# A two-layer decoder: the expert rows are summed on GpSimd one group ahead, and a row that is normed twice takes its statistics once

## What was changed

- GpSimd gets a function `gathered`, which sums the six rows of each token of the next group and adds `XR`, into an own buffer `xn`. It stands in GpSimd's program ahead of the last pair of a group's norms. VectorE then takes `xn` as it is; only for the first group does it still make the sum itself.
- The fetch of `yrows` is issued one group earlier, after the context of the group.
- For the row that is normed twice, the factor of the second norm is worked out from the variance of the first (`dve_twice`), and the twice normed row `o` is written ahead of the once normed `x`.
- The gains and shifts of the last block's two norms are no longer applied to rows on VectorE, but to columns by ScalarE, in its copies of the transposed rows out of PSUM.
- The warming matmuls ahead of the first norm of a group go from 16 to 4.

```diff
@@ -54,9 +54,9 @@
 
 MATS = ["s0q", "s0k", "s0v", "x0q", "x0k", "x0v", "x0o", "s1q", "s1k", "s1v", "x1q", "x1k", "x1v", "x1o",
         "rq", "rk", "rv", "rp", "ro"]
-COLS = ["s0q", "s0k", "x0q", "x0k", "x1q", "x1k"]
+COLS = ["s0q", "s0k", "x0q", "x0k", "x1q", "x1k", "g1", "b1", "g2", "b2"]
 KCOLS = ["x0", "x1"]
-ROWB = ["s0v", "x0v", "x0o", "x1v", "x1o", "g1", "b1", "g2", "b2"]
+ROWB = ["s0v", "x0v", "x0o", "x1v", "x1o"]
 CONST = {"ident": P, "tri": P, "head": HH, "ebase": E0, "slot": PAIRS, "kth": TOP0, "rbase": GT, "pe": P}
 
 
@@ -223,6 +223,7 @@
         yrows = sb("yrows", [P, GT * TOP0, D])
         src2 = sb("src2", [P, GT, D])
         acc = sb("acc", [P, GT, D])
+        xn = sb("xn", [P, GT, D])
         gate = sb("gate", [P, GT, E1])
         sel1 = sb("sel1", [P, GT, E1 + 4])
         rep1 = sb("rep1", [P, GT, E1 + 4])
@@ -632,9 +633,13 @@
 
         act = nc.scalar.activation
 
-        def act_xT(a, use, s, bk, dst=xT):
+        def act_xT(a, use, s, bk, dst=xT, affine=None):
             _, tk = mine(s)
             once(a, sem("xT_mm"), use, s)
+            if affine is not None:
+                act(dst[:, tk], bank(bk)[:, 0:SW], ACT.Identity, bias=bc["b" + affine], scale=bc["g" + affine])\
+                    .then_inc(sem("xT_ready"), 1)
+                return
             act(dst[:, tk], bank(bk)[:, 0:SW], ACT.Copy).then_inc(sem("xT_ready"), 1)
 
         def act_self(a, L, u, s):
@@ -720,14 +725,15 @@
             act_xT(a, use_xT(g, 1), s, c)
             yield
             yield from act_cross(a, X1, use_cross(g, 0), s)
-            act_xT(a, use_xT(g, 2), s, c)
+            act_xT(a, use_xT(g, 2), s, c, affine="1")
 
             for j in range(2):
-                act(ctx2[:, SB * s:SB * s + SB, j, :], bank(c)[:, 0:SW].rearrange("p (b k) -> p b k", b=SB), ACT.Copy)\
+                act(ctx2[:, SB * s:SB * s + SB, j, :], bank(c)[:, 0:SW].rearrange("p (b k) -> p b k", b=SB), ACT.Identity,
+                    bias=bc["b1"], scale=bc["g1"])\
                     .then_inc(sem("ctx_self"), 1)
             yield
             yield from act_cross(a, R1, use_cross(g, 1), s, rel=g)
-            act_xT(a, use_xT(g, 3), s, c, xT2)
+            act_xT(a, use_xT(g, 3), s, c, xT2, affine="2")
             yield
             once(a, F1("lg_mm"), g, s)
             tl, _ = mine(s)
@@ -831,7 +837,7 @@
             def asked(self, n):
                 return self.g * self.per + (n + 1)
 
-        def dve_ln(ch, done, s, src, dst, gain=None, shift=None):
+        def dve_ln(ch, done, s, src, dst):
 
             tl, _ = mine(s)
             n = ch.ask()
@@ -849,11 +855,37 @@
             for t in range(ST):
                 i = ST * s + t
                 last = V.tensor_scalar(dst[:, i, :], src[:, i, :], mv[:, slot, t, 0:1], rstd[:, slot, t:t + 1], ALU.subtract, ALU.mult)
-            if gain is not None:
-                yield from ch.step(last)
-                yield from ch.step(V.tensor_tensor(dst[:, tl, :], dst[:, tl, :], bcast(gain, 1, ST), ALU.mult))
-                last = V.tensor_tensor(dst[:, tl, :], dst[:, tl, :], bcast(shift, 1, ST), ALU.add)
             last.then_inc(done, 1)
+
+        def dve_twice(ch, g, s):
+
+            n = ch.ask()
+            slot = n % RING
+            for t in range(ST):
+                last = V.bn_stats(stats[:, ST * s + t, :], x[:, ST * s + t, :])
+            yield from ch.step(last, apart=True)
+            for t in range(ST):
+                last = V.bn_aggr(mv[:, slot, t, :], stats[:, ST * s + t, :])
+            yield from ch.step(last)
+            V.tensor_scalar(ve[:, slot, :], mv[:, slot, :, 1], 1.0 + EPS, EPS * EPS, ALU.mult, ALU.add).then_inc(sem("ve_ready"), 1)
+            yield "step"
+
+            first = ch.ask()
+            V.tensor_scalar(ve[:, first % RING, :], mv[:, slot, :, 1], EPS, None, ALU.add).then_inc(sem("ve_ready"), 1)
+            ch.eng.wait_ge(sem("rstd_ready"), ch.asked(n))
+            for t in range(ST):
+                i = ST * s + t
+                last = V.tensor_scalar(o[:, i, :], x[:, i, :], mv[:, slot, t, 0:1], rstd[:, slot, t:t + 1], ALU.subtract, ALU.mult)
+            last.then_inc(X1("ln_ready"), 1)
+            yield "step"
+
+            once(ch.eng, X1("ln_ready"), use_cross(g, 0), s)
+            ch.eng.wait_ge(sem("rstd_ready"), ch.asked(first))
+            for t in range(ST):
+                i = ST * s + t
+                last = V.tensor_scalar(x[:, i, :], x[:, i, :], mv[:, slot, t, 0:1], rstd[:, first % RING, t:t + 1],
+                                       ALU.subtract, ALU.mult)
+            last.then_inc(sem("x1_done"), 1)
 
         def dve_self(d, ch, L, u, s, src):
             ba, bb, bcc, bd = banks(s)
@@ -1022,15 +1054,18 @@
             once(d, R0("z_mm"), g, s)
             V.tensor_tensor(XR[:, bass.ds(g * GT + ST * s, ST), :], tiles(bb), x[:, tl, :], ALU.add).then_inc(R0("xr_done"), 1)
 
-        def dve_second(d, ch, g, s):
+        def dve_second(d, ch, g, s, ahead=True):
             bd = banks(s)[3]
             tl, tk = mine(s)
 
-            d.wait_ge(sem(f"y_in{s}"), g * 16 + 16)
-            yield from ch.step(V.tensor_reduce(x[:, tl, :], yrows[:, TOP0 * tl.start:TOP0 * tl.stop, :].rearrange("p (t k) d -> p t d k", t=ST), AX.X, ALU.add))
-            d.sem_inc(sem("y_used"), 1)
-            yield from ch.step(V.tensor_tensor(x[:, tl, :], x[:, tl, :], XR[:, bass.ds(g * GT + ST * s, ST), :], ALU.add))
-            yield from dve_ln(ch, N1("ln_ready"), s, x, x)
+            if ahead:
+                d.wait_ge(sem("sum_ready"), g * 2 + (s - 1))
+            else:
+                d.wait_ge(sem(f"y_in{s}"), 16)
+                yield from ch.step(V.tensor_reduce(xn[:, tl, :], yrows[:, TOP0 * tl.start:TOP0 * tl.stop, :].rearrange("p (t k) d -> p t d k", t=ST), AX.X, ALU.add))
+                d.sem_inc(sem("y_used"), 1)
+                yield from ch.step(V.tensor_tensor(xn[:, tl, :], xn[:, tl, :], XR[:, tl, :], ALU.add))
+            yield from dve_ln(ch, N1("ln_ready"), s, xn, x)
             yield
             yield
             yield from dve_self(d, ch, S1, use_self(g), s, x)
@@ -1038,18 +1073,16 @@
 
             def finish(proj):
                 yield from ch.step(V.tensor_tensor(x[:, tl, :], proj, x[:, tl, :], ALU.add))
-                yield from dve_ln(ch, sem("x1_done"), s, x, x)
-
+                yield from dve_twice(ch, g, s)
+            yield from dve_cross(d, ch, X1, use_cross(g, 0), s, finish)
+            yield
+
+            def finish_rel(proj):
+
+                d.wait_ge(sem("out_done"), g * 16 + 16)
                 once(d, sem("x1_done"), g, s)
-                yield from dve_ln(ch, X1("ln_ready"), s, x, o, br["g1"], br["b1"])
-            yield from dve_cross(d, ch, X1, use_cross(g, 0), s, finish)
-            yield
-
-            def finish_rel(proj):
-
-                d.wait_ge(sem("out_done"), g * 16 + 16)
                 yield from ch.step(V.tensor_tensor(src2[:, tl, :], proj, x[:, tl, :], ALU.add))
-                yield from dve_ln(ch, R1("ln_ready"), s, src2, o, br["g2"], br["b2"])
+                yield from dve_ln(ch, R1("ln_ready"), s, src2, o)
 
                 yield from ch.step(V.tensor_tensor(acc[:, tl, :], x[:, tl, :], src2[:, tl, :], ALU.add))
             yield from dve_cross(d, ch, R1, use_cross(g, 1), s, finish_rel, rel=g)
@@ -1136,7 +1169,7 @@
 
             done = GROUPS * LN_FIRST
             ch = Chain(d, "v_chain_c", Norms(done))
-            alternate(lambda s: dve_second(d, ch, 0, s))
+            alternate(lambda s: dve_second(d, ch, 0, s, ahead=False))
             done += LN_SECOND
             with d.Fori(0, GROUPS - 1) as g:
                 norms = Norms(done, g, LN_SECOND + LN_MOE)
@@ -1214,19 +1247,22 @@
 
             made_v = made_rows.rearrange("(p n) d -> p n d", p=P)
             sp.wait_ge(sem("returned"), 16 * PAIRS)
-            for g in range(GROUPS):
-
-                sp.wait_ge(sem("y_used"), 2 * g + 2)
+            def products(g):
                 for s in range(STREAMS):
                     mine_k = slice(ST * s * TOP0, ST * (s + 1) * TOP0)
                     sp.dma_start(yrows[:, mine_k, :], made_v[:, (g * GT + ST * s) * TOP0:(g * GT + ST * (s + 1)) * TOP0, :])\
                       .then_inc(sem(f"y_in{s}"), 16)
+
+            products(0)
+            for g in range(GROUPS):
                 sp.wait_ge(R1("v_ready"), g * 8 + 4 * GROUPS)
                 context(g)
+                sp.wait_ge(sem("y_used"), 2 * g + 4)
                 if not g:
-                    sp.wait_ge(sem("y_used"), 4)
                     sp.dma_start(keys, io["keys"]).then_inc(sem("kv_in"), 16)
                     sp.dma_start(values, io["values"]).then_inc(sem("kv_in"), 16)
+                if g + 1 < GROUPS:
+                    products(g + 1)
 
                 for t in range(ST):
                     for s in range(STREAMS):
@@ -1283,9 +1319,25 @@
                 pool.wait_ge(sem("yb_ready"), n + 1)
```

(31 more changed lines are left out.)

## What the kernel has to compute

```python
x = _layernorm(x + self_attention_0(x))
x = _layernorm(x + cross_attention_0(x, ctx))
x = _layernorm(x + moe_0(x))        # 64 experts, 6 per token, plus a shared part: y + z
x = _layernorm(x + self_attention_1(x))
x = _layernorm(x + cross_attention_1(x, ctx))
x = _layernorm(x + _L1_ffn_ref(x))
```

```python
def _forward(src, ...):
    x = _layernorm(src, ln1_g, ln1_b)          # (x - m) * rsqrt(v + 1e-05) * g + b
    ...                                        # self-attention with relative positions
    src = src + attn_out
    x2 = _layernorm(src, ln2_g, ln2_b)
    sel = sigmoid(x2 @ sel_w)                  # the 4 largest of 32 become gates
    h = relu(einsum('bsd,edh->bseh', x2, keys))
    moe_out = einsum('bseh,ehd,bse->bsd', h, values, gate)
    return src + moe_out
```

## The kernel as it stood

| what | before |
|---|---|
| median of three runs | 1053.5 us (1052.45 to 1055.24) |
| the profiled execution's own time, and its span | 1055.79 us, 1054.0 us |
| busy: TensorE, VectorE, ScalarE, GpSimd | 81%, 57%, 34%, 16% of the span |
| first group of the second half | from 363 to 497 us |
| groups two, three and four | about 161, 165 and 166 us |
| experts of the last group | from 989 to 1054 us |
| chain that ended last, by engine | TensorE 53%, VectorE 27%, issue 8%, GpSimd 5%, ScalarE 4%, DMA 2% |

### Its profile

The page is one execution under the profiler, slowest core; times in us unless marked ns, Lnnn a source line. Parts: engine busy times, 40 slices in busy tenths (PEclk is TensorE's granted clock), DMA queues, the critical chain, the costliest instruction groups (busy, mean ns, idle before and its releaser), DMA issues.

```text
span 1054.0 us, 17458 instructions
## 1 busy us (share of the span) xinstructions
PE 853.2 (81%) x6244; PEld 543.5 (52%) x6244; DVE 601.9 (57%) x1896; ACT 361.5 (34%) x722; POOL 169.0 (16%) x196
## 2 busy tenths in 40 slices
PE   4777878778649388889779897889898788898997
PEld 3454545545337244435556554566545455555575
DVE  4555475654313155466566567647677657558666
ACT  2524326242003116422253432235333125253232
POOL 0007235171436500100000001000101000100100
PEclk9999999999879789999999999889998889999999
DMA  9402010000347250090000090000082000033000
GB/s 322 196 1 53 1 38 3 5 16 0 110 137 202 75 185 2 25 293 2 0 2 1 20 299 13 0 1 2 1 250 80 2 1 1 1 117 123 11 2 10
DMA packets 73890, 68.55 MB, mean 65 GB/s; under 512 B 57116, under 2 KB 66074, under 8 KB 72667
## 3 DMA queue, kind: packets, MB, share of 16 engines
q1 hardware_dynamic: 66075, 65.79, 19.7%
q0 software_dynamic: 5632, 0.77, 0.5%
q10 hardware_dynamic: 2112, 1.05, 0.3%
HBM read 39.56 MB, written 39.26 MB: 75 GB/s over the span
## 4 chain that ended last, share of the span: by engine, by line
PE 53%; DVE 27%; issue 8%; POOL 5%; ACT 4%; DMA 2%; DVEq 0%; SPq 0%; POOLq 0%; ACTq 0%
PE PS L563 10%; PE PS L557 8%; PE PS L540 8%; DVE mx L943 4%; DVE work L944 4%; PE PS L390 4%; DVE acc L1076 4%; POOL rstd L1254 3%; PE PS L410 3%; DVE stats L840 2%; PE PS L605 2%; PE PS L370 2%; PE PS L425 2%; PE PS L419 2%; ACT work L682 2%
## 5 line engine op out<-in xcount | busy, mean ns | idle before, releaser
L540 PE MATMUL PS<-warm_b,ones_b 128*128 128x512 bf16 x872 | 239.7, 401 | 23.2 <-DMA yrows<-made_rows 17.3
L1076 DVE SCALAR_TENSOR_TENSOR acc<-PS,gate,acc 128x128 f32<-128x128 f32 x512 | 143.9, 343 | 128.7 <-PE PS L563 128.6
L563 PEld LDWEIGHTS PS<-late,land 128*128 128x128 f32 x1024 | 139.5, 201 | 87.3 <-issue 86.4
L1254 POOL TENSOR_TENSOR rstd<-ve,half 128x2 f32<-128x2 f32 x64 | 43.8, 701 | 762.8 <-DVE ve L845 762.8
L563 PE MATMUL PS<-late,land 128*128 128x128 f32 x1024 | 143.9, 286 | 16.0 <-DVE acc L1076 16.0
L557 PE MATMUL PS<-xT,late 128*128 128x512 f32 x256 | 143.0, 642 | 9.6 <-ACT land L743 6.1
L540 PEld LDWEIGHTS PS<-warm_b,ones_b 128*128 128x128 bf16 x872 | 85.3, 103 | 105.6 <-issue 54.0
L743 ACT ACTIVATE land<-PS 128x512 f32<-128x512 f32 x128 | 77.1, 602 | 143.3 <-PE PS L557 143.3
L1261 POOL DMA_INDIRECT taken_rows<-tab,dest x96 | 94.0, 979 | 90.3 <-DVE dest L1016 62.6
L682 ACT ACTIVATE work<-work 128x1024 f32<-128x1024 f32 x48 | 51.1, 1064 | 131.0 <-DVE work L944 131.0
L638 ACT ACTIVATE xT<-PS 128x256 f32<-128x256 f32 x48 | 18.5, 386 | 175.6 <-PE PS L319 175.6
(11 more groups left out here) (176 smaller groups left out, 1038.2 us busy)
## 6 DMA issues: line engine op xcount, KB each, us to landing
relbuf<-big SPq DMA_DIRECT2D x16, 1016.0 KB, 4.6
work<-in_w SPq DMA_DIRECT2D x24, 352.0 KB, 5.5
big<-relbuf SPq DMA_DIRECT2D x32, 256.0 KB, 4.1
made_rows<-yrows SPq DMA_DIRECT2D x4, 1536.0 KB, 15.8
yrows<-made_rows SPq DMA_DIRECT2D x8, 768.0 KB, 6.2
ctx<-in_ctxT SPq DMA_DIRECT2D x16, 256.0 KB
late<-taken_rows SPq DMA_DIRECT2D x8, 402.0 KB, 6.7
taken_rows<-yrows SPq DMA_DIRECT2D x2, 1536.0 KB, 7.9
```

What stands on the lines that cost most here:

```text
L540: mm(bank(bk), ones_b[:], warm_b[:], start=True, stop=True)
L563: last = mm(PS[:, output[(e - 1) % n], t * D:(t + 1) * D], he[:, (e - 1) % 2, t * P:(t + 1) * P], values[:, e - 1, :], start=True, stop=True)
L1076: last = V.scalar_tensor_tensor(acc[:, t, :], PS[:, output[(e - 1) % n], t * D:(t + 1) * D], gate[:, t, e - 1:e], acc[:, t, :], ALU.mult, ...
L1254: G.tensor_tensor(rstd[:, slot, :], ve[:, slot, :], half[:], ALU.pow).then_inc(sem("rstd_ready"), 1)
```

## On the chip

The kernel now needs 3.8% less time.

The changed kernel takes 1013.42 us (median of four runs, 1010.31 to 1016.52), beside 1053.66 us for the kernel before (1052.45 to 1055.24). The ratio is 0.9617, with a 95% interval of 0.9585 to 0.965: 40 us, 3.8%. The profiled execution has a span of 1014.7 us, against 1054.0 us before.

The account below looks back on a forecast made before the run. VectorE's latency was taken to set the end where TensorE waits for a group's first norm. Savings of 18, 3, 13 and 4 us sum to 38 us; less a little, 1017 us was predicted, range 1005 to 1033 us.

Parts of the forecast that it names:

- The sums: Start of each later group: two row reductions and two adds leave VectorE's chain, 6.1 us in each of three groups, 18 us.
- The warming matmuls: Start of the first group: the chain is 44 matmuls of 0.28 us each; twelve fewer save about 3 us.
- The twice normed row: Behind the cross-attention: gained row starts without waiting for gain and shift, VectorE's next expert work about 3.3 us earlier, 13 us over four groups.
- the norm before routing: Last norm of each group: one stream's gain and shift and the waiting behind the other go, about 1.1 us, 4 us in all.
- the deduction for a lower clock: Second half: a little taken off the 38 us for expert work filling the freed time and a lower clock; no separate size.
- GpSimd's additions: Long relative attention: twelve additions per group on GpSimd, after 17.60 us of idleness, expected to be hidden.
- the way to a slower kernel: Additions finish after the last norm is asked for, or slow VectorE in relative attention, over 10 us a group: near 1060 us; slower 0.03.

## Looking back

### Why the prediction was right, and where it was off

**The main cause, as forecast.** I had said that VectorE's small steps hold TensorE back in three places of each group, and that taking steps out shortens the kernel by 38 us, from 1053.5 to 1017 us after a small deduction. The steps are the six-row sums ahead of the first norm, the second statistics with gain and shift on the row that is normed twice, and gain and shift ahead of the last routing. The kernel went from 1053.7 to 1013.4 us. In the traces, the stretches that end in the transposes of these three norms lost 17.7, 12.1 and 5.5 us, 35 of 42 us in the second half. Each part was also measured alone: with only the norms and gains changed the kernel took 0.981 (0.978 to 0.985) of the time before, with only the sums moved and the warming matmuls cut 0.988 (0.983 to 0.994), with both 0.962 (0.959 to 0.965). That the number came out so close is partly luck: the forecast terms gave 35 us instead of 38, self-attention gave 7.0 us that I had not forecast, and the second half began 3.1 us later in this execution.

**The sums, 18 us in three groups.** Measured 15.3. The 6.1 us of reductions and adds did leave VectorE, but in the third and fourth group TensorE became the later one. In the fourth it stood still for 2.59 us at the branch back to the loop's start; the rows of the first stream were ready at about 801.1 us, and the transposes began at 802.6, behind eight expert products at 1.92 instead of 1.05 us and four warming matmuls. The stretch fell by 4.7 us in each of the two. In the second group, whose start is not behind a jump back of the loop, the stretch fell by the full 5.9 us.

**The warming matmuls (they only keep TensorE busy), 3 us in the first group.** Measured 2.5 in the trace (12.25 to 9.79 us of them). Their cut as a whole is not visible in the times: with 16 put back the ratio to before was 0.9616 (0.958 to 0.965), against the change's 0.9617.

**The twice normed row, 13 us, and the norm before routing, 4 us.** Measured 12.1 and 5.5. Expert work behind the first of these started 3.4 us after the first normalised row, where I had said that VectorE would get there 3.3 us earlier than before (the rows I had cited give 3.5); it was 2.5 us earlier, because the rows of `x` took 2.11 us beside GpSimd and not 1.2.

**The step that failed: the deduction for a lower clock.** I had taken something off for expert work in the freed time and a lower clock. The clock did not fall: over whole executions its mean was 0.947 to 0.956 in four of the changed kernel, and 0.936 to 0.951 in 37 of the kernel before, on several chips. In the traces the gain shows in the self-attention behind the first norm of groups two to four, which ran at a granted clock of 1.00, 1.00 and 0.86 instead of 0.93, 0.87 and 0.79 and took 69.8 instead of 76.8 us: 7.0 us that my sum did not have. The cause I give is that TensorE no longer waits 1.3 to 4.4 us for that norm. With the norms alone changed, its wait stayed, the clock was 0.93, 0.77 and 0.78, and the stretch took 79.6 us. With only twelve more warming matmuls in the old wait, the kernel gained 0.4% (0.9957, 0.9921 to 0.9993), and the worst of the three stretches fell from 27.0 to 24.0 us with its clock. The direction holds in every trace: six kernels without that wait had 69.8 to 74.1 us, the two with all of it 76.8 and 79.6. The size does not: the changed kernel with its additions moved, as fast as the change (0.963), had 0.93, 0.86 and 0.86 and 74.1 us. So what the shorter wait gives back lies between about 3 and 7 us of the 76.8, and one trace of each kernel does not say where. The Trainium skill, in "TensorE: Matmul & The Clock Gate", section "What's actually happening", says that a gate lets through all or half of the pulses by how busy the array has been. The traces agree on two speeds, with eight expert products at 1.05 us or at 1.92 us.

**GpSimd's additions.** I had said that they would be hidden in the relative attention, and named as the way to a slower kernel that they slow VectorE there. They were ready in time: at the start of a group VectorE does not wait for them. But they do slow it. They begin right behind the reciprocal roots of the twice normed row, beside VectorE's rows, and those take 0.50 us on average instead of 0.34. In the change the rows so slowed are those of `x`, which come behind the rows that TensorE transposes. They are not free even so: VectorE's next expert sum comes behind them, and TensorE's expert products waited 1.13 us for it in the second and third group, against 0.29 us in the fourth, which has no additions. With the sums moved alone, gain and shift still on VectorE, the slowed rows were the transposed ones themselves: 5.1 instead of 2.6 us, and the stretch grew by 2.0, 3.6 and 3.6 us in the three groups that have additions and not in the fourth. With the additions held back until no row work was near, rows and stretches were as in the kernel before. The Trainium skill states in "SBUF — State Buffer", section "Who interferes with whom", that a VectorE instruction with two SBUF inputs contends with a GpSimd instruction that reads SBUF, and that one in a two-port mode does so too. The runs agree for gain and shift, which have two SBUF inputs: 0.52 and 0.61 us on average with the additions, 0.42 without. A copy out of PSUM beside the additions kept its 0.69 us. The row operations were slowed as well, and no run shows in which mode they ran.

**What stays open.** The two parts alone gave about 12 and 20 us, both together 40. With the additions held back the sums alone gave 14 us (0.986, 0.983 to 0.990), which leaves 6 us, about as much as the intervals allow for. Part of the rest can be the collision, which costs the changed kernel less than it costs the sums alone, and part the clock: with the sums alone the self-attention took 73.0 us, in the change's trace 69.8. Neither is shown, as the changed kernel with its additions moved had 74.1 us there and the same time.

### What to carry to other kernels

Look for the place where the busiest engine waits for a chain of short steps: here a step taken out was worth nearly its whole duration (5.9 of 6.1 us), until the other engine's own queue became the later one (4.7 us), and some clock that was not lost in the wait came on top. Work moved to GpSimd is not free for VectorE: check which of its row operations run beside it, and what waits for the work behind them. Two parts of a change can be worth more together than apart, so measure each alone before dropping one.

### What the hardware showed that I had not expected

- An addition of 128x256 float32 on GpSimd took 0.72 us, little more than its reciprocal roots of 128x2 (0.71 us).
- ScalarE's copy of 128x256 out of PSUM with a gain and a shift for each partition took 0.56 us, the plain copy 0.38.
- Executions of one and the same kernel differ by up to 1.3% (the kernel before on one chip: 1048.18 to 1061.65 us), and their granted clock with them: with the additions moved in the changed kernel, 1010.0 us at a mean clock of 0.956, 1013.67 at 0.95, 1017.99 at 0.946 and 1019.02 at 0.945.
